# Flamingo block on one chip: first heads' forward pieces moved into the preparation stage, key stores on ScalarE's queue

## The chip, the cores and the metric

The kernel runs on all 8 cores of one Trainium2 chip, each core on its own share of the work, without talking to the others. The metric is the device time of the slowest core in microseconds (us). Engines are called PE (TensorE: matmuls), DVE (VectorE), ACT (ScalarE), POOL (GpSimd) and SyncE (it computes nothing and issues transfers). Each engine has a queue of instructions that it works through in order; engines wait for each other by counters (semaphores). A transfer (DMA) is issued by one of these queues and carried out by the core's 16 DMA engines.

## What is computed

Two gated layers; in each a cross attention of 256 queries per batch entry on 1601 context rows, then a mixture of experts. The change lies in the first cross attention (8 batch entries, 16 heads of width 8):

```
x = x + tanh(g_xattn[0]) * xattn0(layernorm(x), ctx, ctx, biases, pad_mask, attn_mask, Wq, bq, Wk, bk, Wv, bv, Wo, bo)
x = x + tanh(g_ffn[0])   * ffn0(layernorm(x))          # 8 experts, each takes its top tokens
x = x + tanh(g_xattn[1]) * xattn1(layernorm(x), ctx)   # layer norm, rotary positions, key lengths
x = x + tanh(g_ffn[1])   * ffn1(layernorm(x))          # 32 experts, 6 per token
# xattn0, per batch entry b and head h:
#   s = q[b,h] @ k[b,h].T * 8**-0.5 + masks   (256 x 1601)
#   out = softmax(s) @ v[b,h], then all heads @ Wo.T + bo
```

Every core computes xattn0 for all 8 batch entries and 16 heads (128 head steps) and takes its own entry later. Keys and queries are split into a high and a low float16 part, so that float16 matmuls carry float32 accuracy.

## The kernel before

**Preparation (`prepare0`).** For each batch entry nb the context, transposed (128 x 1664 float32, 832 KB), is loaded into one of three buffers (`load`, L250). PE multiplies it by the key weights in four column pieces (`keys`, L327), ACT adds the bias and writes the high half to a staging buffer `kst` (L385), DVE writes the low half (L422), and SyncE stores both to DRAM (`store_keys`, L260); ACT takes the values from PSUM into `w.values` (L372, L375). `kst` has two buffers, so ACT and DVE wait before batch nb until the store of batch nb - 2 has landed. Beside this run the layer norm of x, the queries (PE L351, L355; stored at L287), the clamping of the masks (DVE L430 to L434, POOL L492) and the statistics of the core's context (DVE L456 on, ACT's square root L406, a row stored at L316). The key loads of a head group read the stored keys of its batch back in another layout: `load_keys0` (L197) issues eight DMAs for a group of four heads, pieces j = 0 to 3 with 17 and with 8 rows, `load_queries0` (L205) two. There are three group buffers. Each attention group also needs constant key rows (L301) and a row of the padding mask (L293).

**Attention (`attend0`).** For head n, `forward` (L597) computes the scores with the queries on the partitions in eight pieces, `row_max` (L753) adds the mask and takes the maximum of each piece, `negative_max` (L762) joins them, and `give_max` (L543) writes the result into a row of the queries by two small DMAs. Then `cover` (L610: masks) and `score` (L625) compute the transposed scores with mask and maximum in them, ACT exponentiates (`exponent`, L709, four slots), and `weigh` (L640, L645) multiplies by the values. `ITERATIONS` runs from -4: in iteration it the forward pieces of head it + 4 are computed (`AHEAD0` = 3) beside the exponents of head it, so that in iterations -4 to -1 there are forward pieces alone. The order on every engine is the order of the code; the two stages are separate blocks, and the second begins when every engine is through with the first.

The order of SyncE's queue in the preparation is written out by hand; at its end stand

```python
load(7); ctx load; store_keys(5)
sp.wait_ge(rows_stored, 16 * 5)       # L308: queries, padding row
sp.wait_ge(const_loaded, ...)         # L309: constant key rows among them
sp.wait_ge(keys_stored[0], 32)        # L310: batch 0's keys
load_keys0(sp, w, 0); load_queries0(sp, w, 0)
store_keys(6); store_keys(7)
```

## Time and profile before

| | us |
|---|---|
| median of 3 runs (lowest, highest) | 1114.75 (1112.34, 1128.33) |
| profiled execution | 1114.98 |
| span of the slowest core, cores 1 and 7 | 1113.1 |
| spans of the other cores | 1102.5 to 1111.2 |
| granted TensorE clock, mean of a core's span | 0.917 to 0.925 |
| busy in the slowest core: PE, DVE, ACT, POOL | 975.4, 896.6, 761.0, 221.4 |

Times in the profile count from the start of the span; the execution's own time is 1.9 above the span. The busy share of an engine is an average over stages. The stages here, read from the page's 40 slices and the time line: preparation until about 102, attention of layer 0 until about 716, then the rest. The clock is the share of 2.4 GHz that TensorE was granted (0.50 is 1.2 GHz). DMA share is the mean busy share of the 16 DMA engines. In the list of waits, a wait for several counters is put down to the one that came last by the profile.

### The profile page before, as it was taken

Reading aid. Unit: us, or ns where it says so; the run is one execution under the profiler, and the core shown is the slowest. Engines: PE = TensorE matmul, PEld = TensorE weight load, DVE = VectorE, ACT = ScalarE, POOL = GpSimd, SP = SyncE. Lnnn points to the kernel's source line nnn. Section 1 sums busy time; section 2 is a strip of 40 time slices with the busy share of each in tenths; the row PEclk is TensorE's granted clock in tenths of the full one; section 3 lists DMA queues with packets and bytes.
Section 4 is the critical chain, followed back from the end, with each engine's and each line's share of the span. In section 5 each row is a group of like instructions: output and inputs, shape, how many; then the busy total and the mean of one; then the engine's idle time right before and its main releaser. Section 6 shows DMA issues by size and latency. Waiting matters only on the chain. (4 is left out here: it accounts for less than half of the span.)

```text
span 1113.1 us, 28558 instructions; the slowest of 8 cores (1102.5 to 1113.1 us)
## 1 busy us (share of the span) xinstructions
PE 975.4 (88%) x10912; PEld 465.2 (42%) x10912; DVE 896.6 (81%) x3121; ACT 761.0 (68%) x1079; POOL 221.4 (20%) x193
## 2 busy tenths in 40 slices
PE   5746999999999999999999999987364688999967
PEld 3533333333333333333333333326243455556646
DVE  6615999999999999999999999927798677775316
ACT  3423599999999999999999999982250154444432
POOL 2003001121000000000000000001343178788830
PEclk9877799999999999999999999997566599999979
DMA  7893111211111111111111111001700302212010
GB/s 204 216 290 133 24 40 38 54 38 40 33 23 27 23 25 25 22 28 23 26 25 25 25 24 27 9 2 52 257 1 0 74 21 56 62 29 51 2 52 7
DMA packets 81254, 59.31 MB, mean 53 GB/s; under 512 B 44580, under 2 KB 72694, under 8 KB 80733
## 3 DMA queue, kind: packets, MB, share of 16 engines
q1 hardware_dynamic: 81117, 57.48, 20.1%
q8 instruction: 87, 1.43, 0.5%
q14 instruction: 50, 0.41, 0.1%
HBM read 40.74 MB, written 9.09 MB: 45 GB/s over the span
## 5 line engine op out<-in xcount | busy, mean ns | idle before, releaser
L709 ACT ACTIVATE a_probs<-psS 128x1024 f32<-128x1024 f32 (+2 forms) x512 | 428.3, 862 | 43.2 <-PE psS L625 40.2
L753 DVE CUSTOM_DVE_ANT_0 a_junk<-psT,a_mask 128x384 f16<-128x384 f32 (+1 forms) x683 | 372.2, 571 | 8.6 <-PE psT L597 8.4
L640 PE MATMUL psX<-a_probs,a_values 128*9 128x256 f32 x3072 | 237.7, 381 | 1.4 <-ACT a_probs L709 1.4
L625 PE MATMUL psS<-a_queries,a_keys 64*128 64x256 f16 x1664 | 214.7, 274 | 1.6 <-ACT psS L717 0.8
L597 PE MATMUL psT<-a_keys,a_queries 64*128 64x384 f16 (+1 forms) x683 | 205.7, 344 | 0.8 <-DVE a_top L753 0.4
L753 DVE CUSTOM_DVE_ANT_0 a_junk<-psX,a_mask 128x384 f16<-128x384 f32 (+1 forms) x341 | 194.4, 570 | 4.7 <-PE psX L597 4.6
L610 PE MATMUL psS<-a_mask_t,a_stack 128*64 128x512 f16 (+1 forms) x1024 | 146.5, 366 | 0.4 <-ACT a_probs L709 0.3
L717 ACT COPY psS<-a_filling 128x1024 f32<-128x1024 f32 x128 | 130.3, 1018 | 9.0 <-PE psS L662 5.0
L597 PE MATMUL psX<-a_keys,a_queries 64*128 64x384 f16 (+1 forms) x341 | 117.1, 344 | 1.6 <-DMA a_keys<-a_kd 1.5
L768 DVE COPY psS<-a_filling 128x512 f32<-128x512 f32 x128 | 88.9, 695 | 20.3 <-ACT a_probs L709 19.6
L597 PEld LDWEIGHTS psT<-a_keys,a_queries 64*128 64x128 f16 x683 | 59.5, 94 | 97.6 <-issue 51.8
L625 PEld LDWEIGHTS psS<-a_queries,a_keys 64*128 64x128 f16 x1664 | 75.0, 94 | 58.4 <-issue 40.8
L1187 POOL MEMSET r_ones<- 128x128 f16 x1 | 0.2, 204 | 488.9 <-POOLq L826 488.9
L1730 ACT ACTIVATE a_probs<-psS 128x1024 f32<-128x1024 f32 (+1 forms) x56 | 54.0, 964 | 58.3 <-PE psS L1609 58.3
L753 DVE DVE_READ_ACCUMULATOR2_ANT a_top<- 128x1 f32 x1024 | 84.5, 83 | 0.0
L640 PEld LDWEIGHTS psX<-a_probs,a_values 128*9 128x9 f32 x3072 | 46.8, 88 | 86.6 <-issue 52.7
L610 PEld LDWEIGHTS psS<-a_mask_t,a_stack 128*64 128x64 f16 x1024 | 36.1, 108 | 84.4 <-ACT a_probs L709 71.4
L1634 PE MATMUL psX<-a_probs,a_values 128*64 128x256 f32 x416 | 59.0, 403 | 0.0
L1965 POOL TENSOR_TENSOR a_acc<-a_acc,a_probs 128x512 f32<-128x512 f32 x40 | 50.8, 1269 | 22.3 <-ACT a_probs L1730 19.5
L1609 PE MATMUL psS<-a_both 64*128 64x256 f16 x624 | 49.8, 274 | 5.0 <-ACT a_probs L1730 4.7
L597 PEld LDWEIGHTS psX<-a_keys,a_queries 64*128 64x128 f16 x341 | 32.0, 94 | 49.7 <-issue 26.3
L1967 POOL TENSOR_TENSOR a_acc<-a_acc,a_probs 128x512 f32<-128x512 f32 x40 | 50.8, 1270 | 3.1
(392 smaller groups left out, 1353.5 us busy)
## 6 DMA issues: line engine op xcount, KB each, us to landing
a_kd<-p_kst SPq DMA_DIRECT2D x16, 416.0 KB, 9.9
p_ctxT<-in_ctx_t SPq DMA_DIRECT2D x6, 832.0 KB, 11.5
a_keys<-a_kd SPq DMA_DIRECT2D x96, 51.0 KB
a_both<-a_made_first SPq DMA_DIRECT2D x32, 132.0 KB, 2.4
a_queries<-a_lowest SPq DMA_DIRECT2D x256, 0.5 KB, 2.1
a_queries<-a_qd SPq DMA_DIRECT2D x64, 52.0 KB
a_both<-a_made_last SPq DMA_DIRECT2D x32, 100.1 KB, 2.3
a_keys<-a_kd SPq DMA_DIRECT2D x96, 24.0 KB
```

The costliest lines, as they stand in the source:

```text
L597: nc.tensor.matmul(psA[p % 3][:, 0:PIECE[j]], tokens, keys[r, 4 * buf + hh, o:o + PIECE[j]], start=True, stop=True).then_inc(a_full, 1)
L610: nc.tensor.matmul(m.psS[64 * half:64 * half + 64, o:o + len(cs) * T], stack64[:, :], w.mask_t[:, at[0]:at[-1] + 1:step, :], start=True, s ...
L625: ins = nc.tensor.matmul(m.psS[:, o:o + T], keys[r, 4 * buf + hh, key_cols(cs[x])], queries[r, buf, hh, :], start=False, stop=True, skip_g ...
L640: ins = nc.tensor.matmul(psO[o:o + VW, :], w.values[:, b, PROB_ORDER[at], h, :], probs[:, n % 2, at, :], start=(sl == 2), stop=False, skip ...
L709: nc.scalar.activation(dst, slot_chunks0(sl), ACT.Exp).then_inc(exp_done, 1)
L717: nc.scalar.copy(slot_chunks0(1), w.filling[:, 0:len(SLOT_ORDER[1]), :]).then_inc(filled[1], 1)
L753: nc.vector.tensor_tensor_reduce(junk[:, (8 * n + i) % 3, 0:PIECE[j]], psA[(8 * n + i) % 3][:, 0:PIECE[j]], mask[:, t, PIECE_AT[j]:PIECE_A ...
L768: nc.vector.tensor_copy(slot_chunks0(3), w.filling[:, len(SLOT_ORDER[1]):, :]).then_inc(filled[3], 1)
L1634: ins = nc.tensor.matmul(w.sums[64 * hd:64 * hd + 64, :], w.values[:, n % 2, c, 64 * hd:64 * hd + 64], w.probs[:, k % RING1, 2 * hd + x, : ...
L1730: nc.scalar.activation(dst, src, ACT.Exp).then_inc(exp_done, 1)
L1965: nc.gpsimd.tensor_tensor(acc, acc, src[:, :, 0, :], ALU.add).then_inc(sum_step, 1)
L1967: nc.gpsimd.tensor_tensor(acc, acc, src[:, :, 1, :], ALU.add).then_inc(sum_done, 1)
```

## The change

- **Early pieces.** The 32 forward pieces, row maxima and four joined maxima of heads 0 to 3 (group 0, `EARLY0` = 4) run in the preparation, in batches 5, 6 and 7: one piece behind each key matmul, and up to two behind the values of each of the first three quarters, one behind the fourth. They use two of the PSUM banks that the values used; the values alternate between the other two from batch 5 on. SyncE loads groups 0 and 1 in this stage and gives the four maxima. `ITERATIONS` starts at 0.
- **Stores.** Key and query stores are issued by ACT, behind the values of the batch. The staging has four buffers; two of them lie in the buffer of the raw mask, used once both mask rounds are through. ACT waits for all key stores before the first exponent.
- **Order on SyncE.** All masks and the filling are loaded early, key rows ahead of load 4, group 0 right behind load 5 and ahead of load 6; group 1 behind load 7.
- **Constants.** 21 constants come in three packed DMAs and one of its own instead of one each.
- **Small moves.** ACT's Tanh goes from the end of the stage to batch 3; the statistics' square root goes to batch 7; the statistics are split over batches 6 and 7.

The functions `forward0`, `row_max0`, `negative_max0`, `give_max0` are those of the attention, now outside of it; `forward0` is shown, with its new banks and waits.

```diff
+PACKS = dict(
+    key_pack=[("wk0", (P,)), ("wv0", (P,)), ("bk0", (1,))],
+    query_pack=[("ident", (P,)), ("wq0", (P,)), ("bq0", (1,)), ("lows", (1,))],
+    later_pack=[("below", (P,)), ("ones", (P,)), ("wo0", (P,)), ("bo0", (E,)), ("earlier", (GR, GR)), ("weight8", (X0,)),
+                ("scanreset", (OWN * X1,)), ("earlier_tiles", (OWN, NT)), ("gates", (4,)), ("bv0", (1,)), ("ln_g", (1,)),
+                ("ln_b", (1,)), ("fold0", (D0 + 1,))])
+KEY_BUFFER = [0, 1, 0, 1, 2, 3, 0, 1]
...
+EARLY0 = 4
+GROUP_LOADS = 16 * 10
...
+def piece_bank(m, p):
+    return m.psT[1 + p % 2] if p < 8 * EARLY0 else m.psT[p % 3]
+
+def forward0(nc, pe, m, w, n, i):
+    buf, hh, p = n // 4 % KEPT0, n % 4, 8 * n + i
+    if i == 0 and n % 4 == 0:
+        pe.wait_ge(w.group_loaded[buf], GROUP_LOADS * (n // 4 // KEPT0 + 1))
+    depth = 2 if p < 8 * EARLY0 else 3
+    if p >= depth:
+        pe.wait_ge(w.a_read, p - depth + 1)
+    t, j = i // 4, i % 4
+    r, o = slice(64 * (j % 2), 64 * (j % 2) + 64), j // 2 * BANK
+    half = w.queries[r, buf, hh, :].rearrange("p (s t) -> p s t", t=TT)[:, :, t]
+    nc.tensor.matmul(piece_bank(m, p)[:, 0:PIECE[j]], half, w.keys[r, 4 * buf + hh, o:o + PIECE[j]],
+                     start=True, stop=True).then_inc(w.a_full, 1)
...
+    TWO_BANKS = 5
+    def early_pieces(nb, q, beside_keys):
+        first = 11 * (nb - 5) + (q if beside_keys else 4 + 2 * q)
+        count = 1 if beside_keys else min(2, 7 - 2 * q)
+        return range(first, min(first + count, 8 * EARLY0)) if nb >= 5 else ()
...
+        spare = raw[:, :, :, :].rearrange("p r k t -> p (r k t)").bitcast(F16)
+        kst += [spare[:, i * 2 * KW:(i + 1) * 2 * KW].rearrange("p (a c) -> p a c", a=2) for i in range(2)]
...
                 load(0)
-                for name in KEY_CONSTS:
-                    sp.dma_start(m.loaded[name], m.source[name]).then_inc(const_loaded, 16)
+                sp.dma_start(m.packs["key_pack"][:, :], dram["key_pack"]).then_inc(const_loaded, 16)
                 for half in range(2):
                     tiles = slice(half * NT // 2, (half + 1) * NT // 2)
                     sp.dma_start(m.x[:, tiles, :], dram["x"][:, tiles, :]).then_inc(x_loaded[half], 16)
-                for name in FIRST_CONSTS:
-                    sp.dma_start(m.loaded[name], m.source[name]).then_inc(first_loaded, 16)
+                sp.dma_start(m.packs["query_pack"][:, :], dram["query_pack"]).then_inc(first_loaded, 16)
                 load(1)
                 load_mask(0)
-                store_keys(0)
+                load_mask(1)
                 load(3)
+                sp.dma_start(w.filling[:, :, :], dram["mask_fill"]).then_inc(attn_loaded, 16)
                 load(2)
-                for name in LATER_CONSTS:
-                    sp.dma_start(m.loaded[name], m.source[name]).then_inc(later_loaded, 16)
                 sp.dma_start(pad8[:, :], dram["pad"]).then_inc(later_loaded, 16)
+                sp.dma_start(m.packs["later_pack"][:, :], dram["later_pack"]).then_inc(later_loaded, 16)
+                sp.dma_start(w.stack64[:, :], dram["stack"]).then_inc(later_loaded, 16)
                 sp.dma_start(w.qd[PAD_ROW:AUG:MAX_ROW - PAD_ROW, :, :], dram["query_rows"].unsqueeze(1).to_broadcast([2, H, TOK])
                              ).then_inc(rows_stored, 16)
-                load_mask(1)
-                store_keys(1)
-                load(4)
-                sp.dma_start(w.attn_mask[:, 0, :], dram["attn_mask"][:, 0, :]).then_inc(attn_loaded, 16)
-                sp.wait_ge(q_lo, 4)
-                for row, part in ((0, 0), (D0, 0), (AGAIN, 1)):
-                    sp.dma_start(w.qd[row:row + D0, :, :].rearrange("d h t -> (d h) t"),
-                                 qst[:, part, :]).then_inc(rows_stored, 16)
-                store_keys(2)
-                load(5)
-                sp.dma_start(w.attn_mask[:, 1, :], dram["attn_mask"][:, 1, :]).then_inc(attn_loaded, 16)
-                sp.wait_ge(padded, 1)
-                sp.dma_start(w.kd[:, PAD_ROW, :, :], pad16[:, :].unsqueeze(1).to_broadcast([B, H, KW])
-                             ).then_inc(rows_stored, 16)
-                store_keys(3)
-                load(6)
-                sp.dma_start(w.filling[:, :, :], dram["mask_fill"]).then_inc(attn_loaded, 16)
                 sp.wait_ge(mask_step, ZEROED)
                 for j in range(4):
                     p0, c0, n = 64 * (j % 2), j // 2 * BANK, BANK if j == 0 else PIECE[j]
                     sp.dma_start(w.keys[p0 + MAX_ROW:p0 + MAX_ROW + 1, :, c0:c0 + n],
                                  dram["key_rows"][j:j + 1, 0:n].unsqueeze(1).to_broadcast([1, KEPT0 * 4, n])
                                  ).then_inc(const_loaded, 16)
-                store_keys(4)
+                load(4)
+                for t in range(TT):
+                    sp.dma_start(w.attn_mask[:, t, :], dram["attn_mask"][:, t, :]).then_inc(attn_loaded, 16)
+                sp.wait_ge(mask_step, ZEROED + 3 * MASK_ROUNDS + 1)
+                sp.dma_start(w.kd[:, PAD_ROW, :, :], pad16[:, :].unsqueeze(1).to_broadcast([B, H, KW])
+                             ).then_inc(rows_stored, 16)
+                load(5)
+                sp.wait_ge(rows_stored, 16 * 5)
+                sp.wait_ge(const_loaded, 16 * 5)
+                sp.wait_ge(keys_stored[0], 32)
+                load_queries0(sp, w, 0)
+                load_keys0(sp, w, 0)
+                load(6)
+                sp.dma_start(ctx[:, :, :], dram["ctx"]).then_inc(ctx_loaded, 16)
                 load(7)
-                sp.dma_start(ctx[:, :, :], dram["ctx"]).then_inc(ctx_loaded, 16)
-                store_keys(5)
-                sp.wait_ge(rows_stored, 16 * 5)
-                sp.wait_ge(const_loaded, 16 * (len(KEY_CONSTS) + 4))
-                sp.wait_ge(keys_stored[0], 32)
-                load_keys0(sp, w, 0)
-                load_queries0(sp, w, 0)
-                store_keys(6)
-                store_keys(7)
+                load_queries0(sp, w, 1)
+                load_keys0(sp, w, 1)
+                for n in range(EARLY0):
+                    give_max0(sp, w, n)
...
+                        early_forwards(early_pieces(nb, q, True))
+                def early_forwards(pieces):
+                    for p in pieces:
+                        if p == 0:
+                            pe.wait_ge(v_taken, 4 * TWO_BANKS)
+                        forward0(nc, pe, m, w, p // 8, p % 8)
...
+                def store_keys(nb):
+                    act.wait_ge(keys_lo, 4 * nb + 4)
+                    for part in range(2):
+                        act.dma_start(w.kd[nb, D0 * part:D0 * (part + 1), :, :].rearrange("d h c -> (d h) c"),
+                                      kst[KEY_BUFFER[nb]][:, part, :]).then_inc(keys_stored[nb % 4], 16)
+                def store_queries():
+                    act.wait_ge(q_lo, 4)
+                    for row, part in ((0, 0), (D0, 0), (AGAIN, 1)):
+                        act.dma_start(w.qd[row:row + D0, :, :].rearrange("d h t -> (d h) t"),
+                                      qst[:, part, :]).then_inc(rows_stored, 16)
...
                 for nb in range(1, B):
                     keys(nb)
-                    take_values(nb)
-                    if nb == 6:
+                    if nb == B - 1:
                         act.wait_ge(ctx_step, 3)
                         nc.scalar.activation(m.var[:, 0:SC], m.var[:, 0:SC], ACT.Sqrt).then_inc(ctx_turn, 1)
+                    take_values(nb)
+                    if nb == 1:
+                        store_queries()
+                    store_keys(nb)
+                    if nb == 3:
+                        act.wait_ge(later_loaded, 16 * 3)
+                        nc.scalar.activation(m.gates[:, :], m.gates[:, :], ACT.Tanh).then_inc(s.tanh, 1)
...
+        ITERATIONS = range(HEADS + 2)
...
                 fill_first(0)
+                for i in range(4):
+                    act.wait_ge(w.keys_stored[i], 32 * (B // 4))
...
```

Three places show how the instructions move. First PE, from the keys of batch 5 on (`wk`, now part of `key_pack`, are the key weights, `p_xT` the context buffer of batch 5, `psS` the key banks, `a_keys` and `a_queries` the group buffers). Before:

```order
L327 MATMUL psS<-p_xT,wk 128x449
L327 MATMUL psS<-p_xT,wk 128x384 x3
L339 MATMUL psT<-wv,p_xT 128x128 x3
L339 MATMUL psT<-wv,p_xT 65x128
L339 MATMUL psT<-wv,p_xT 128x128 x3
L339 MATMUL psX<-wv,p_xT 128x128 x6
```

Now:

```order
L392 MATMUL psS<-p_xT,key_pack 128x449
L246 MATMUL psT<-a_keys,a_queries 128x449
L392 MATMUL psS<-p_xT,key_pack 128x384
L246 MATMUL psX<-a_keys,a_queries 128x384
L392 MATMUL psS<-p_xT,key_pack 128x384
L246 MATMUL psT<-a_keys,a_queries 128x384
L392 MATMUL psS<-p_xT,key_pack 128x384
L246 MATMUL psX<-a_keys,a_queries 128x384
L412 MATMUL psX<-key_pack,p_xT 128x128 x3
L412 MATMUL psX<-key_pack,p_xT 65x128
L246 MATMUL psT<-a_keys,a_queries 128x449
L246 MATMUL psX<-a_keys,a_queries 128x384
```

One forward piece stands behind each of the four key matmuls (the first pieces before the second key matmul), and two behind the values of a quarter; the same in batches 6 and 7.

Second, SyncE's queue around the loads of group 0 (`a_kd` the stored keys, `a_qd` the stored queries, `c_rows` the statistics row). Before, from load 7 to the next block:

```order
L250 DMA p_ctxT<-in_ctx_t 128x1664
L306 DMA xn<-in_ctx 128x1664
L260 DMA a_kd<-p_kst 128x1664 x2
L197 DMA a_keys<-a_kd 17x4x512
...
L197 DMA a_keys<-a_kd 8x4x384
L205 DMA a_queries<-a_qd 26x4x256 x2
L260 DMA a_kd<-p_kst 128x1664 x4
L316 DMA c_rows<-c_rows 26x128
L242 UNCONDITIONAL_BRANCH
```

Now, from load 4 on:

```order
L331 DMA p_ctxT<-in_ctx_t 128x1664
L363 DMA a_mask<-in_attn_mask 128x1664 x2
L365 DMA a_kd<-p_q 8x16x1664
L331 DMA p_xT<-in_ctx_t 128x1664
L226 DMA a_queries<-a_qd 26x4x256 x2
L218 DMA a_keys<-a_kd 17x4x512
L218 DMA a_keys<-a_kd 8x4x512
...
L218 DMA a_keys<-a_kd 8x4x384
L331 DMA p_ctxT<-in_ctx_t 128x1664
L374 DMA xn<-in_ctx 128x1664
L331 DMA p_ctxT<-in_ctx_t 128x1664
L226 DMA a_queries<-a_qd 26x4x256 x2
```

The ten loads of group 0 now stand between loads 5 and 6, behind the padding row's store, and ten more for group 1 behind load 7; the stores are gone from this queue.

Third, ACT from the keys of batch 7 to the first exponents. Before:

```order
L385 ACTIVATE p_kst<-psS,bk 128x384 x3
L372 COPY a_values<-psT 65x16x8
L375 COPY a_values<-psT 128x3x16x8 x2
L375 COPY a_values<-psX 128x3x16x8 x2
L408 COPY c_rows<-psS 26x128
L410 ACT_TABLE_LOAD
L410 ACTIVATE gates<-gates 128x4
L242 UNCONDITIONAL_BRANCH
L700 UNCONDITIONAL_BRANCH
L717 COPY psS<-a_filling 128x1024
L709 ACTIVATE a_probs<-psS 128x1024 x2
```

Now:

```order
L465 ACTIVATE p_kst<-psS,key_pack 128x384 x3
L499 ACT_TABLE_LOAD
L499 ACTIVATE var<-var 128x13
...
L451 COPY a_values<-psT 128x3x16x8
L471 DMA a_kd<-p_kst 128x1664 x2
L508 COPY c_rows<-psS 26x128
L323 UNCONDITIONAL_BRANCH
L792 UNCONDITIONAL_BRANCH
L809 COPY psS<-a_filling 128x1024
L801 ACT_TABLE_LOAD
L801 ACTIVATE a_probs<-psS 128x1024 x2
```

The table load for the Tanh is gone from here; one stands before the square root and one before the first exponent, and two stores are issued behind the values.

## Rows read from the trace of the kernel before

**Rows 1.** stretches of core 1: length, busy us per engine (instructions), clock, DMA share, GB/s

```profile
24.00:28.00 4.00, 4.00 (x12) 1.93 (x11) 2.25 (x3) 1.44 (x3) 2.26 (x2) 1.00 0.01 3
32.00:40.00 8.00, 7.93 (x43) 5.78 (x43) 7.63 (x9) 5.52 (x12) 0.00 (x0) 1.00 0.44 76
40.00:80.00 40.00, 20.57 (x98) 14.72 (x97) 10.96 (x15) 11.08 (x27) 0.00 (x0) 0.76 1.00 288
88.00:92.00 4.00, 4.00 (x22) 2.83 (x21) 3.72 (x27) 0.48 (x1) 0.00 (x0) 1.00 0.12 43
92.00:98.00 6.00, 1.90 (x16) 1.52 (x14) 2.51 (x7) 5.44 (x13) 0.00 (x0) 1.00 0.12 36
102.00:122.21 20.21, 18.24 (x49) 4.15 (x50) 18.16 (x73) 1.02 (x2) 5.09 (x2) 0.50 0.18 51
122.21:716.00 593.79, 593.39 (x7612) 222.15 (x7608) 577.37 (x2186) 555.21 (x756) 20.09 (x35) 0.99 0.13 29
```

**Rows 2.** ACT's waits until 100 us: waiter, releaser, total us, times, longest

```profile
ACT p_kst L385 <- DMA a_kd<-p_kst: 28.9, 3, 13.0
```

**Rows 3.** time line of SyncE: start, us, line, operation, count

```profile
43.92 2.15 SPq L293 DMA_DIRECT2D a_kd<-p_pad  x1
...
56.69 4.92 SPq L301 DMA_DIRECT2D a_keys<-in_key_rows  x4
...
82.72 13.88 SPq L197 DMA_DIRECT2D a_keys<-a_kd  x8
96.64 0.90 SPq L205 DMA_DIRECT2D a_queries<-a_qd  x2
...
100.23 1.12 SPq L316 DMA_DIRECT2D c_rows<-c_rows  x1
...
103.00 3.97 SPq L197 DMA_DIRECT2D a_keys<-a_kd  x4
```

**Rows 4.** time line of DVE: keys of batch 6, first and last of 32 maxima

```profile
84.94 2.26 DVE L422 SCALAR_TENSOR_TENSOR p_kst<-psS,bk,p_kst 128x449 f16<-128x449 f32 x4 [6.90 <-ACT p_kst L385]
...
103.49 0.63 DVE L753 CUSTOM_DVE_ANT_0 a_junk<-psT,a_mask 128x449 f16<-128x449 f32 x1 [0.90 <-PE psT L597]
...
119.05 0.56 DVE L753 CUSTOM_DVE_ANT_0 a_junk<-psT,a_mask 128x384 f16<-128x384 f32 x1
```

**Rows 5.** time line of ACT: end of the preparation, first exponents

```profile
96.03 1.28 ACT L410 ACT_TABLE_LOAD   x1
97.33 0.20 ACT L410 ACTIVATE gates<-gates 128x4 f32<-128x4 f32 x1
...
122.21 1.94 ACT L709 ACTIVATE a_probs<-psS 128x1024 f32<-128x1024 f32 x2 [18.19 <-PE psS L625]
```

**Rows 6.** time line of PE: keys and values of batches, opening, first cover

```profile
79.77 5.36 PE L327 MATMUL psS<-p_ctxT,wk 128*128 128x449 f32 x8 [5.75 <-DMA p_ctxT<-in_ctx_t]
...
87.87 2.85 PE L327 MATMUL psS<-p_ctxT,wk 128*128 128x449 f32 x8
...
92.12 1.50 PE L339 MATMUL psX<-wv,p_ctxT 128*128 128x128 f32 x12
...
101.96 1.01 PE L662 MATMUL psS<-a_mask_t 128*128 128x512 f16 x2 [6.23 <-PEq L242]
...
120.24 1.07 PE L610 MATMUL psS<-a_mask_t,a_stack 128*64 128x512 f16 x4
```

**Rows 7.** SyncE's waits from 60 to 84 us

```profile
SPq L310 <- DMA a_kd<-p_kst: 3.4, 1, 3.4
```

**Rows 8.** DMAs issued 42.98 to 43.9, and 97 to 100: count, KB, median us to landing

```profile
p_xT<-in_ctx_t SPq DMA_DIRECT2D x1, 832.0 KB, 22.2
a_mask<-in_attn_mask SPq DMA_DIRECT2D x1, 832.0 KB, 23.8
...
a_kd<-p_kst SPq DMA_DIRECT2D x4, 416.0 KB, 5.0
```

267 lines of the change are left out of this document (137 added, 130 removed).

## The prediction

> **What bounds the kernel now.** I read the spans of the cores first, in the profile's head: 1102.5 to 1113.1 us, at nearly the same clock everywhere. So the metric is set by the core whose preparation is longest, and I work on core 1 (1113.1). Second, the table by stretches, where the reader should see three regimes [rows 1]. From 40 to 80 us the DMA engines are full (share 1.00) while PE works half the time and DVE a quarter. From 102.00 to 122.21 PE runs at the lower clock level and ACT does 1.02 us of work: this is the head start of four heads. From 122.21 on, PE, DVE and ACT are all above 93% busy. The third view, the list of waits, says who is late in the first regime: ACT stands 28.9 us in three waits before the keys of batches 3, 4 and 5, the longest 13.0, each time until a key store has left the staging buffer [rows 2]: with two buffers, compute waits for transfers. Fourth, SyncE's rows in the time line show what ends the stage. ACT is through at 97.53 [rows 5], but SyncE issues the eight key loads of group 0 from 82.72 to 96.60, then queries, four stores and the statistics row, until 101.35, and only then does the next block begin [rows 3]. DVE then works through 32 row maxima without a gap worth naming, 103.49 to 119.61 [rows 4], and the first exponent starts at 122.21 [rows 5]. From there to the end are 990.9 us, which the change leaves as they are.
>
> **What can be saved, and what it costs.** The 32 pieces leave the stretch before the first exponent. What stays in it, at the lower clock level: the opening matmuls 1.01, three pieces at the 0.5 that DVE's pace gives, the cover 1.07 and the scores 0.90 (from the cover's end at 121.31 to the exponent) [rows 4 to 6], 4.5 us in all. The Tanh is moved ahead and the square root comes last, so ACT now loads its table once more just before the first exponent; the table load of before takes 1.28 and the function behind it starts at once (97.33) [rows 5]. That makes 5.8 us from the block's start to the first exponent in place of 20.3 (101.96 to 122.21): **a gain of 14.5**. By the Trainium skill ("ScalarE: Activation LUTs", What ACT_TABLE_LOAD costs) a switch costs 2.66 us with its drain; by that the gain would be 13.1. The row is of this kernel, I keep 1.28.
>
> Against it stands the stage itself, which I time step by step.
>
> *Transfers.* The same bytes move, plus group 1's loads. What changes is when DMA has nothing to do: before, it was idle from 24 to 28 us (share 0.01) and half idle from 32 to 40 (0.44, SyncE was issuing 14 small constants one by one) [rows 1]. Packing the constants, and bringing masks and filling earlier, fills these holes: 4 + 8 x 0.56 = 8.5 us.
>
> *When group 0 can be asked for.* Before, SyncE stood until 82.72 [rows 3, 7]. Its last 3.4 us of waiting are put down to a key store, but batch 0's store, which line 310 asks for, was made long ago; of the three conditions the last issued is the key rows (56.69 to 61.61), and I take these. Now they are issued near 30 us, so the last condition becomes the padding row's store: DVE's mask work of batch 2 and the conversion hold it to about 44.5, nearly where it was (43.92). Its landing has no row; the context load and mask just ahead of it took 22.2 and 23.8 us [rows 8], so before it landed between 67.3 and 82.7. I take 72.5, a little behind the mask, as it uses eight partitions only; minus the 8.5 us of holes is **64**.
>
> *How long the loads take.* Queries 0.90 and eight key loads 13.88 of issue, then about 2 to landing: 17, so **group 0 lands at 81**. Must it be 14? Behind a free queue four key loads were issued in 3.97 [rows 3], which would give 8 for eight; but the eight were slow even while the DMA share was 0.12 (92 to 98 us) [rows 1], so I stay with the 13.88. The Trainium skill ("DMA: Bandwidth & Descriptors", Why a DMA increments its semaphore by 16 and not by 1) says that the engines used are the largest number up to 16 that divides the outer dimensions: 17 rows then go through one engine. By that rule 14 stands whatever the traffic, by the short burst the sum would be 6 us lower.
>
> *What stands behind it.* On PE the first early piece sits behind the first key matmul of batch 5. Batch 5's context lands near 62 (65.2 before [rows 8], issued some 4 us later now, less the holes), so PE stands there some 18 us, and ACT and DVE behind it; load 6 stands behind the ten loads in SyncE's queue, but lands by 84, in time for batch 6. The three batches, which before ran in the shadow of transfers, are now in one row with the pieces. A batch on PE takes 5.75 at the full clock, from 87.87 to 93.62 [rows 6]; eleven pieces, estimated at 0.2 to 0.33 each, add 2.2 to 3.6. DVE needs 2.26 for the keys and 11 x 0.50 for maxima (16.1 us for 32), 7.8 in all [rows 4]. So PE bounds: 8.0 to 9.4, I take 9.0 with the hand-over between engines. Three batches are 27, less 0.7 for the matmul already done, plus 2.7 for the first microseconds at the lower level (the keys of a batch after a pause took 5.36 against 2.85 [rows 6]): **29, until 110**.
>
> *The tail.* ACT's last copies and two store issues about 1.8, the statistics row 1.12 and 0.6 to the next block [rows 3, 6]: 3.5. **The next block starts at 113.5 instead of 101.96, a loss of 11.6.** SyncE's new loads of group 1 and four pairs of maxima stand ahead of that row, but PE covers them: load 7 is issued near 79.5, the loads take 15 to 20, the maxima some 5 for four pairs, done near 105. If that cover goes it costs what they overrun (third case below). ACT's new wait for all key stores sits before the first exponent; the last store is issued near 111.5, and the last four of before took 5.0 to landing [rows 8], so it is down by 117, inside the 5.8. ACT's issues of queries and keys in batch 1 delay batch 2 by some us; what hides them is the same 18 us pause.
>
> Sum: -14.5 + 11.6 = **-2.9**. Profiled time 1114.98, so 1112.1; the median of the runs, 1114.75, lies 0.2 below the profiled one. **I predict 1112 us.**
>
> **The rivals.** *Forecast, 0.49:* the pieces are not beside the last batches, they hold them up: 1105 to 1118.
>
> *Transfers come sooner, 0.22.* For it: four buffers instead of two end ACT's three waits (28.9 us together [rows 2]), and if the padding store lands at 58 (the holes filled and no more than the 22.2 of its neighbour) and the loads need 8 to 14, group 0 is there at 70 to 74. Against it: with every issue on SyncE the engines were full from 40 to 80 us [rows 1], so they were not short of work there. Price: 7 to 11 sooner, batches at 8.3 give 2 more: 1099 to 1105. Everything hidden would be the transfers' own end: full share for 77 us, one batch of 9, tail 3.5, first exponent at 95 to 98, so 1088 to 1091; I give this end 0.04 of the 0.22.
>
> *SyncE's queue ends the stage, 0.17.* Group 1's ten loads are issued right behind load 6, the context and load 7, when DMA is full again. The key rows of before show such small loads under full DMA: issued by 61.61, they held SyncE until 82.72 [rows 3, 7]. If group 1 takes 25 to 30 us, the maxima are given near 113 to 116 and the block starts at 118 to 121: 4.5 to 7.5 more, 1117 to 1120. It decides if group 1's issue ends later than 105.
>
> *The clock stays low, 0.12, and the kernel becomes slower.* From 102.00 to 122.21 PE is busy 18.24 of 20.21 us and yet has 0.50, with these same pieces; in the batches it rose from the lower level (keys in 5.36 us at 79.77) to 1.00 by 88 [rows 1, 6]. The new stretch mixes the two, behind an 18 us pause. If it stays at 1.2 GHz a batch is about 2 x 5.75 + 11 x 0.4 = 15.9 instead of 9: 21 for three, less the 2.7 already counted: +18, 1130. It decides if the granted clock of the stretch from the first early piece to the last is under 0.6. Against it: the f32 matmuls are most of the mixture.
>
> **Numbers.** The prediction is the likeliest case's. Its own bounds (landing of group 0 at 77 to 86, batches 8.1 to 10) give 1105 to 1118; to leave out no more than 0.2 the range takes most of the second and third case and the near part of the fourth: **1098 to 1127**. A change under 2%, 22 us, is what a measurement of this kernel hardly tells from none. Faster by that needs 1092.5: only the end of the second case, 0.04. Slower by that needs 1137: low clock and a late queue together, 0.03. Within: 0.93.
>
> **What would show it.** In the profile of the changed kernel: DMA share near 1 from 8 to 60 us without the holes (if not, the 8.5 is wrong); on SyncE the first load of group 0's queries near 64, and some 14 us for the key loads; on PE one pause of 15 to 20 us between the first and second key matmul of batch 5, released by a load of a_keys; three batches of 9 to 10 us at clock 1.00 behind it; the next block at 113 to 114 and the first exponent 5.8 us later, with a table load of 1.28 before it; from there 991 us to the end. If PE's pause is missing and the block starts before 105, the second case is right; if the clock row reads 0.50 there, the fourth; if PE is through 5 us before the block starts, the third. What would make it wrong altogether is another stretch after the first exponent that differs from 991 by more than 3 us.

## The result, and the profile after

| | before | changed |
|---|---|---|
| median of 12 runs | 1113.91 | 1116.11 |
| profiled execution | 1114.98 | 1115.22 |
| spans of the 8 cores there | 1102.5 to 1113.1, mean 1108.3 | 1107.8 to 1113.4, mean 1110.3 |
| first exponent, core by core | 114.5 to 123.2, mean 119.2 | 118.6 to 120.9, mean 120.0 |

The ratio is 1.0022, 95% interval 1.0012 to 1.0032: the change makes the kernel slightly slower, by about 2.4 us, where the forecast was 2.9 us faster. In two later series of both kernels the ratio was 1.0082 (1.0054 to 1.0110) and 1.0089 (1.0053 to 1.0124), for a second reason that comes below. Executions in which a whole die ran at a clearly lower clock (up to 1231.5 us) are left out of the ratios.

Core 0 is now the slowest, and the one read here:

```profile
core 0: 1113.4 us, clock 0.916
```

SyncE's time line on that core (start, us, line, operation, count), which answers to [rows 3]:

```profile
45.92 0.31 SPq L365 DMA_DIRECT2D a_kd<-p_q  x1
...
59.93 0.75 SPq L226 DMA_DIRECT2D a_queries<-a_qd  x2
60.72 10.61 SPq L218 DMA_DIRECT2D a_keys<-a_kd  x8
71.37 0.63 SPq L331 DMA_DIRECT2D p_ctxT<-in_ctx_t  x1
```

Group 0 is asked for at 59.93 in place of 82.72, load 6 only behind it, at 71.37. TensorE's time line, batches 5 to 7, against [rows 6]:

```profile
69.45 0.92 PE L392 MATMUL psS<-p_xT,key_pack 128*128 128x449 f32 x2
78.64 0.53 PE L246 MATMUL psT<-a_keys,a_queries 64*128 64x449 f16 x1 [8.27 <-DMA a_keys<-a_kd]
...
89.81 1.02 PE L392 MATMUL psS<-p_ctxT,key_pack 128*128 128x449 f32 x2
...
100.11 1.02 PE L392 MATMUL psS<-p_ctxT,key_pack 128*128 128x449 f32 x2
```

PE pauses 8.27 us for group 0 behind the first key matmul of batch 5; from the first piece to batch 6 are 11.2 us, batch 6 takes 10.3, and batch 7 lasts until the turn of the statistics at 113.09. ScalarE's time line at the seam, against [rows 5], and three stretches (columns as in [rows 1]):

```profile
118.68 1.28 ACT L801 ACT_TABLE_LOAD   x1 [1.39 <-PE psS L717]
119.98 1.94 ACT L801 ACTIVATE a_probs<-psS 128x1024 f32<-128x1024 f32 x2
```

```profile
78.60:110.00 31.40, 29.08 (x119) 14.39 (x120) 25.07 (x98) 13.07 (x26) 0.00 (x0) 0.93 0.30 100
110.00:113.00 3.00, 3.00 (x14) 2.27 (x14) 2.01 (x11) 0.48 (x1) 0.00 (x0) 0.56 0.00 0
119.98:744.50 624.52, 621.25 (x7971) 231.31 (x7971) 590.59 (x2226) 584.62 (x795) 20.64 (x36) 0.99 0.13 27
```

From the first piece to 110 us PE is busy 29.08 of 31.40 us at a clock of 0.93: the pieces no longer fill idle time, they make the row of matmuls longer. The next block starts at 115.2, the first exponent 4.75 later.

### The profile page after: what moved, and what is told of

It is laid out like the page before. It is cut to its first block and busy times, and to the rows that moved or that the text cites. A ratio compares the mean times of both kernels' runs of the same rounds, so it can differ in the third digit from the quotient of the medians.

```text
span 1113.4 us, 28549 instructions; the slowest of 8 cores (1107.8 to 1113.4 us)
## 1 busy us (share of the span) xinstructions
PE 978.9 (88%) x10912; PEld 468.1 (42%) x10912; DVE 898.0 (81%) x3123; ACT 765.6 (69%) x1081; POOL 221.8 (20%) x194
## 5 line engine op out<-in xcount | busy, mean ns | idle before, releaser
L246 PE MATMUL psT<-a_keys,a_queries 64*128 64x384 f16 (+1 forms) x677 | 201.9, 340 | 10.0 <-DMA a_keys<-a_kd 8.3
L254 DVE CUSTOM_DVE_ANT_0 a_junk<-psX,a_mask 128x384 f16<-128x384 f32 (+1 forms) x347 | 197.9, 570 | 6.3 <-PE psX L246 5.8
```

The source lines that it names most:

```text
L246: nc.tensor.matmul(piece_bank(m, p)[:, 0:PIECE[j]], half, w.keys[r, 4 * buf + hh, o:o + PIECE[j]], start=True, stop=True).then_inc(w.a_ful ...
L254: nc.vector.tensor_tensor_reduce(w.junk[:, p % 3, 0:PIECE[j]], piece_bank(m, p)[:, 0:PIECE[j]], w.attn_mask[:, t, PIECE_AT[j]:PIECE_AT[j] ...
```

## The experiments

Times of whole runs depend here on the slowest of eight cores, so the cores' own spans are used as well. "Undisturbed cores" are those with a mean granted clock of 0.912 or more; what the others have is shown in the second part. Runs with the same letter were made on one chip, the other letters on others, and each time the kernel before ran beside them; all differences are to it. The standard errors of the means are 0.2 to 0.5 us (0.8 for f3). "Pairs at 0.81" counts the core pairs 0 and 1, 2 and 3, 4 and 5, 6 and 7 of all executions.

| run | what | ratio to before (95%) | mean of undisturbed cores, against before | pairs at 0.81 |
|---|---|---|---|---|
| e1 | before again | 1.0002 (0.9969 to 1.0035) | -0.3 | 7 of 44 |
| e2 | no early pieces | 1.0070 (1.0047 to 1.0093) | -0.1 | 12 of 24 |
| e3 | pieces don't wait for group 0 | 1.0019 (0.9995 to 1.0043) | -3.9 | 18 of 46 |
| e4 | two heads, from batch 6 | 1.0076 (1.0053 to 1.0100) | +3.6 | 8 of 24 |
| f1 | changed kernel | 1.0082 (1.0054 to 1.0110) | +2.5 | 21 of 46 |
| f2 | pieces in batches 6 and 7 | 1.0077 (1.0051 to 1.0103) | +4.5 | 13 of 24 |
| f3 | padding rows on GpSimd | 1.0085 (1.0050 to 1.0120) | +2.3 | 15 of 22 |
| f4 | f2, f3, filling late | 1.0062 (1.0038 to 1.0087) | +2.3 | 11 of 46 |
| g1 | changed, with filler | 0.9993 (0.9960 to 1.0026) | +3.9 | 0 of 46 |
| g2 | e2, filler, keys stored first | 0.9993 (0.9948 to 1.0038) | +1.0 | 2 of 42 |
| g3 | f2, filler, load 6 first, keys stored first | 1.0022 (0.9979 to 1.0064) | +2.7 | 3 of 46 |
| g4 | before with packs | 0.9986 (0.9951 to 1.0021) | -6.7 | 18 of 46 |
| h1 | before with packs and filler | 0.9920 (0.9894 to 0.9947) | -8.2 | 1 of 46 |
| h2 | h1, stores on ScalarE's queue | 0.9937 (0.9914 to 0.9960) | -6.1 | 0 of 42 |
| h3 | e2, filler, group 0 behind load 7 | 0.9925 (0.9893 to 0.9957) | -7.2 | 4 of 48 |
| h4 | changed kernel | 1.0089 (1.0053 to 1.0124) | +2.3 | 16 of 36 |

### First part: where the time of the undisturbed cores goes

**e1, the kernel before again**, with no edit.

> The kernel before, unchanged, so that the spans of its eight cores are known from more executions than the one profiled. Theory (the prediction's baseline was wrong: it compared with core 1, the slowest of one execution): the cores' first exponents lie 6 to 9 us apart again, their mean near 119.2 us, the mean span of the cores is 1108 to 1109 us, and which core is slowest changes from execution to execution. Rival (core 1 is the kernel's slow core, and what it gains the kernel gains): core 1 or core 7 is slowest in nearly every execution, by 1.5 us or more over the third.

Measured: first exponents from 114.3 to 121.5, mean 117.9; in the profiled execution core 4 is slowest, and over 75 executions of the kernel before without a disturbed core every core is the slowest at times (core 7 14 times, core 1 13, core 2 4). The theory holds: that core 1 is the slowest in the execution of [rows 1 to 8] is a draw, and not the kernel.

**e2, the change without the early pieces.**

```diff
-EARLY0 = 4
+EARLY0 = 0
 ...
-    TWO_BANKS = 5
+    TWO_BANKS = B
 ...
-                load_queries0(sp, w, 1)
-                load_keys0(sp, w, 1)
 ...
-        ITERATIONS = range(HEADS + 2)
+        ITERATIONS = range(-AHEAD0 - 1, HEADS + 2)
```

> The changed kernel with the early pieces alone undone: 32 forward pieces and row maxima again stand in four iterations ahead of head 0, group 1 is loaded there; packed constants, the four key buffers, the stores on ScalarE's queue and the new place of group 0's loads stay. Theory (the pieces cost the stage as much as the block saves; VectorE is busy with them in either place): the batches 5 to 7 take 6 to 9 us each, the block starts at 93 to 97 us, the first exponent follows 20 us later at 114 to 117, and the run is 2 to 5 us faster than the changed kernel, 1111 to 1114 us. Rival (the new order of SyncE's queue costs, loads 6 and 7 standing behind 10 loads of group 0): block at 102 us or later, first exponent at 121 or later, run 1117 us or more.

Measured: block at 97.2 to 101.3, the first exponent at 118.2 to 122.0, mean 120.0; six cores of that execution stood at 0.81, and the two others, 4 and 5, have the exponent at 118.2 and 118.9. Undisturbed cores are 2.6 us better than f1's (each against the kernel before on its own chip), so the pieces cost; but both theories miss in part, since the rest of the change gives nothing either. TensorE on core 4 shows why: first e2, the keys of batches 6 and 7, then h3, where the loads stand in another order, the keys of batches 5 and 6 (those of 7 start at 76.28):

```profile
81.51 4.87 PE L390 MATMUL psS<-p_ctxT,key_pack 128*128 128x449 f32 x8 [13.79 <-DMA p_ctxT<-in_ctx_t]
...
89.12 2.85 PE L390 MATMUL psS<-p_ctxT,key_pack 128*128 128x449 f32 x8
```

```profile
65.11 2.85 PE L390 MATMUL psS<-p_xT,key_pack 128*128 128x449 f32 x8
...
70.70 2.85 PE L390 MATMUL psS<-p_ctxT,key_pack 128*128 128x449 f32 x8
```

PE stands 13.79 us for load 6. The changed kernel has the same late load, but there the pause for group 0 lies in front of it.

**e3, pieces that needn't wait for group 0.** They read the third group's buffers, which hold cleared data; heads 0 to 3 get wrong maxima.

```diff
-    buf, hh, p = n // 4 % KEPT0, n % 4, 8 * n + i
-    if i == 0 and n % 4 == 0:
+    buf, hh, p = n // 4 % KEPT0 if n >= EARLY0 else 2, n % 4, 8 * n + i
+    if i == 0 and n % 4 == 0 and n >= EARLY0:
```

> The changed kernel with the early pieces reading the third group's cleared buffers, which no load of this stage writes, so that they need not wait for group 0 (heads 0 to 3 get wrong maxima; everything else is computed as before). SyncE waits for group 0 before it gives the maxima. Theory (TensorE's pause for group 0, 8.3 us ahead of the first piece in the profile, is on the path to the stage's end): the block starts 8 to 12 us sooner, at 103 to 107 us, and the run is 7 to 11 us faster, 1105 to 1109 us. Rival (the pause is hidden, since load 6 landed at 80.5 us and load 7 at 85.1 and pace the batches anyway): the block starts 0 to 3 us sooner and the run is 1113 to 1116 us.

Measured: block 5.9 us sooner (mean 109.9 against 115.8), between the theory and the rival; undisturbed cores at 1103.4; of the two executions in which no core stood at 0.81 the times are 1109.5 and 1109.6. The pause is on the path, but not all of it comes back, as TensorE of core 0 shows: the pause moves to load 6.

```profile
62.12 0.36 PE L246 MATMUL psT<-a_keys,a_queries 64*128 64x449 f16 x1
...
78.86 1.86 PE L393 MATMUL psS<-p_ctxT,key_pack 128*128 128x449 f32 x2 [7.44 <-DMA p_ctxT<-in_ctx_t]
```

**e4, sixteen pieces from batch 6 on**, two iterations ahead of head 0.

```diff
-EARLY0 = 4
+EARLY0 = 2
 ...
-    TWO_BANKS = 5
+    TWO_BANKS = 6
 ...
-        first = 11 * (nb - 5) + (q if beside_keys else 4 + 2 * q)
+        first = 11 * (nb - TWO_BANKS) + (q if beside_keys else 4 + 2 * q)
 ...
-        ITERATIONS = range(HEADS + 2)
+        ITERATIONS = range(EARLY0 - AHEAD0 - 1, HEADS + 2)
```

> The changed kernel with 16 early pieces (heads 0 and 1) in batches 6 and 7 in place of 32 in batches 5 to 7; heads 2 and 3 have two iterations ahead of head 0; group 1 is still loaded in the stage. Theory (the pause for group 0 is what the pieces of batch 5 cost): batch 5 takes 6 to 9 us, the block starts at 101 to 105 us, the first exponent comes 13 us later at 114 to 118, and the run is 2 to 6 us faster than the changed kernel, 1110 to 1114 us. Rival (VectorE's time for the pieces is the whole cost, in whichever place): what the stage gains the block loses, first exponent at 119 to 121, run within 1 us of 1116.

Measured: first piece at 82 to 86, block at 106 to 111, first exponent at 119 to 124, and +3.6 us where the changed kernel has +2.5. The theory falls: the rival, which gives no gain, is nearer, and the place of the pause is wrong, since batch 6 waits for load 6 as in e2.

**f1 and h4, the changed kernel again.**

> The changed kernel, unchanged, on the same chip and in the same rounds as the three others. Cores are compared by their own spans: in the last runs some pairs of cores kept a granted clock of 0.81 from about 30 to 185 us and were 8 to 9 us longer for it, in the kernel before too, and these cores are left out of the means. Theory (the early pieces cost the mean core about 3 us, since the run without them had undisturbed cores of 1107.2 us): mean span of the undisturbed cores 1110 to 1111 us against 1107 for the kernel before on this chip. Rival (the 3 us are a difference between chips): both means within 1 us of each other.

> The changed kernel unchanged, on the chip of the three others. Mean span of undisturbed cores 1110 to 1111.5 us as in its two series so far, with the level 0.81 in a quarter to a half of the pairs (21 of 46 in the last series), and 3 to 4 us over the kernel before on undisturbed cores. Rival: the cost on undisturbed cores was a matter of chips, and both lie within 1 us here.

Measured: +2.5 and +2.3 us on undisturbed cores, so the cost is the kernel's and not the chip's; first exponents of such cores at 118.8 to 121.8. The rivals fall; the 3 to 4 us forecast for h4 were too many.

**f2, the pieces in batches 6 and 7.**

```diff
-    TWO_BANKS = 5
+    TWO_BANKS = 6
 ...
-        first = 11 * (nb - 5) + (q if beside_keys else 4 + 2 * q)
-        count = 1 if beside_keys else min(2, 7 - 2 * q)
-        return range(first, min(first + count, 8 * EARLY0)) if nb >= 5 else ()
+        first = 16 * (nb - TWO_BANKS) + (2 * q if beside_keys else 8 + 2 * q)
+        return range(first, first + 2) if nb >= TWO_BANKS else ()
```

> The changed kernel with the 32 early pieces in batches 6 and 7, 16 each, in place of 11, 11 and 10 in batches 5 to 7; batch 5 takes its values through four banks as the batches before it. Theory (the pause in batch 5 for group 0 is the loss; TensorE and VectorE do batch 5 in the time in which they waited): batch 5 ends before 79 us, the block starts at 107 to 110 us, mean span of undisturbed cores 5 to 7 us shorter than the changed kernel's, 1104 to 1106 us. Rival (VectorE or the two banks limit 16 pieces beside 4 key pieces to 17 us a batch or more): block at 113 us or later and a mean span within 2 us of the changed kernel's.

Measured: block at 115.5 to 121.0, undisturbed cores 2 us worse than f1's. Batch 5 is indeed done early, and then TensorE waits for load 6 (core 0):

```profile
83.50 1.86 PE L391 MATMUL psS<-p_ctxT,key_pack 128*128 128x449 f32 x2 [11.23 <-DMA p_ctxT<-in_ctx_t]
```

My theory falls: group 0 was the first of two late transfers, and the second hangs on the queue of the first.

**f3, the padding rows on GpSimd.**

```diff
-                        nc.vector.tensor_scalar(pad16[:, :], pad8[:, :], -1.0, None, ALU.mult).then_inc(mask_step, 1)
 ...
+                pool.wait_ge(q_lo, 4)
 ...
+                nc.gpsimd.tensor_scalar(pad16[:, :], pad8[:, :], -1.0, None, ALU.mult).then_inc(cleared, 1)
```

> The changed kernel with the padding rows converted on GpSimd behind its last query piece, in place of on VectorE behind both mask rounds, so that their store (asked at 45.9 us in the profile, landed 60.2, the last that group 0's loads wait for) can be asked at about 36. Theory (that store is what group 0 waits for): group 0 is asked at 50 to 54 us in place of 59.9 and its first piece comes at 70 to 73 in place of 78.6; block 5 to 8 us sooner, mean span of undisturbed cores 1103 to 1106 us. Rival (the loads of the DMA engines between 36 and 52 us, which are full, decide when the stores land, whatever is asked first; the key store of batch 1 also landed only at 60.3): group 0 asked at 58 us or later, mean span within 2 us of the changed kernel's.

Measured: on core 0 the store is asked at 38.79, 7.1 us sooner, and group 0 at 56.36, 3.6 sooner; over the cores 55.9 to 61.1, mean 58.9 against 60.0 in f1. The mean span did not move (16 undisturbed cores only, the weakest of the means). The rival is nearer: the stores land late whatever is asked first.

**f4, f2 and f3 together and the filling's load behind load 7.**

> The changed kernel with the pieces in batches 6 and 7, the padding rows on GpSimd, and the load of the filling (0.79 MB, before load 2 so far) behind load 7, where the DMA engines are at a third to a half of their time. Theory (group 0's arrival was the limit, and with it gone VectorE's time for keys and pieces is): block at 103 to 107 us, mean span of undisturbed cores 1101 to 1104 us, fastest run 1106 to 1108 and under the kernel before. Rival (the transfers of the batches themselves, each 0.85 MB in and 0.85 MB out, pace batches 3 to 7): block at 107 to 110 us, no gain over the late pieces alone.

Measured: block at 114.0 to 119.6, +2.3 us, that is 2.2 better than f2 and no better than f1. The theory falls with f2's; which of the two additions gives the 2.2 was not separated.

**g3, load 6 ahead of group 0's loads, with f2's places, keys stored first, filler.**

```diff
                 load(5)
+                load(6)
                 sp.wait_ge(rows_stored, 16 * 5)
 ...
                 load_keys0(sp, w, 0)
-                load(6)
```

> All 32 early pieces in batches 6 and 7 as before, now with load 6 ahead of the loads of group 0, batch 1's keys stored ahead of the queries, and the filler. The last run of the late pieces lost to the changed kernel by 2 us on undisturbed cores since batch 6 waited for load 6 (first piece at 84 to 86 us), which SyncE asks for behind ten loads of group 0. Theory (that queue is the limit there): first piece at 76 to 80 us, block at 108 to 112, mean span of undisturbed cores 1103 to 1107 us. Rival (16 pieces, 4 key products and 12 value products cost TensorE and VectorE 16 us or more a batch, wherever they start): first piece at 76 to 80 but block at 113 or later, mean span within 2 us of the changed kernel's 1111.

Measured: first piece at 81.5 to 83.9, block at 113.5 to 115.4, +2.7 us. From the first piece to the block are 32 us on the mean core; less the 2.1 from the turn of the statistics to the block (113.09 to 115.2 in the changed kernel) that is 30 for two batches, 15 a batch. The block is where the rival put it, though the first piece is later than both said. This gives the pieces' price: in h3, above, a batch without pieces takes 5.6 us when its data are there, so 32 pieces cost 30 - 11.2 = 18.8 us here, and in the changed kernel 113.09 - 78.64 - 3 x 5.6 = 17.7. Outside the stage the same pieces took 20.3 - 4.75 = 15.5. The two prices in the stage are estimates: they hold also what DVE's statistics and the low clock of the last batch cost there.

**g1 and g2, filler.** Six products, shown in the second part; g2 also has e2's edit and this:

```diff
+                    store_keys(nb)
                     if nb == 1:
                         store_queries()
-                    store_keys(nb)
```

> The rest of the change without the early pieces, with the same filler, and with ScalarE storing batch 1's keys ahead of the queries (behind them it landed at 60.3 us, and batch 3 waited 18 us for its buffer; in the kernel before it landed at 47.4). Theory (of the rest of the change this order is what takes back the gain): batch 3 starts at 48 to 54 us in place of 60, the block at 90 to 95 us in place of 99, the first exponent at 111 to 115; mean span of undisturbed cores 1100 to 1104 us, and a run of 1105 to 1109 us that is faster than the kernel before. Rival (the DMA engines, full from 36 to 52 us, set the batches in any order): block at 97 us or later, mean span within 1.5 us of the kernel before.

Measured: batch 3's keys start at 45.3 on core 0 (in the changed kernel 60.1), and nothing comes of it: block at 95.9 to 98.9, +1.0 us. The rival holds. Against g1, on the same chip, the pieces are worth +2.9 us (3.9 - 1.0), as in f1 against e2.

**g4 and h1, the kernel before with the packed constants alone, without and with filler.**

```diff
-                for name in KEY_CONSTS:
-                    sp.dma_start(m.loaded[name], m.source[name]).then_inc(const_loaded, 16)
+                sp.dma_start(m.packs["key_pack"][:, :], dram["key_pack"]).then_inc(const_loaded, 16)
```

> The kernel before with the packed constants alone: three loads and one small one in place of 21. Theory of the clock (with the packs TensorE has its weights at once, does batch 0 early and then stands idle for 3 to 5 us for the normalised x, and the level 0.81 follows from that): the idle time of 3 us or more is there, and a quarter to a half of the pairs show 0.81, against 14 of 192 core executions of the kernel before. Rival (the level comes from another part of the change, the stores on ScalarE's queue or the order of the loads): fewer than 1 pair in 8 shows it. Of the time both theories expect little on undisturbed cores: SyncE issues 17 loads fewer, block 0 to 3 us sooner.

> The kernel before with the packed constants and the six filling products, nothing else of the change. Theory (the packs take 6 to 7 us off the preparation, as the undisturbed cores of the last run showed, 1099.9 against 1106.6 us, and the filler keeps the clock up so that no pair falls to 0.81): 0.81 in at most 1 pair of 8, mean span of undisturbed cores 1099 to 1101 us, median run 1105 to 1109 us, faster than both kernels. Rival (the filler's 5 us of TensorE delay the query stage and take back the packs' gain; or the 0.81 comes back): mean span 1104 or more, or median 1113 or more.

Measured: the packs take 6.7 and 8.2 us off the undisturbed cores, more than the 0 to 3 expected; block at 87.0 to 95.4 with the filler. The stretch from 32 to 40 us of core 0 of g4, against [rows 1]:

```profile
32.00:40.00 8.00, 7.35 (x45) 5.61 (x44) 7.93 (x10) 6.04 (x14) 0.00 (x0) 1.00 0.96 267
```

DMA share 0.96 and 267 GB/s, where it was 0.44 and 76 on core 1 and 0.59 and 132 on core 0. On core 0 that is 8 x 0.37 = 3.0 us of transfer time; where the rest of the 6.7 comes from stays open. The hole from 24 to 28 us stays for the most part (0.18 on core 0 of g4). h1 has a median of 1105.95 us, ratio 0.992 (0.9894 to 0.9947): **0.8% faster than the kernel before**, and 21 us below the changed kernel on the same chip (h4, 1127.42), with two key buffers, the stores on SyncE and the four leading iterations as before.

**h2, the stores moved to ScalarE's queue on top of h1.**

```diff
-                store_keys(1)
 ...
+                    if nb == 1:
+                        store_queries()
+                    store_keys(nb)
```

> The same, with the stores of keys and queries moved from SyncE's queue to ScalarE's as the change has them (the queries ahead of batch 1's keys), two key buffers as before; SyncE issues group 0's loads behind load 7 and the context, as before. Theory A (the stores on ScalarE's queue, behind its copies and with the queries first, are what takes back the packs' 7 us in the changed kernel): block 4 to 8 us later than without it, mean span of undisturbed cores 1104 to 1108 us. Theory B (it is the place of group 0's loads ahead of loads 6 and 7): mean span within 1.5 us of the packs alone with the filler.

**h3, group 0's loads behind load 7, without early pieces.**

```diff
                 load(5)
+                load(6)
+                sp.dma_start(ctx[:, :, :], dram["ctx"]).then_inc(ctx_loaded, 16)
+                load(7)
                 sp.wait_ge(rows_stored, 16 * 5)
```

> The change without early pieces (with the filler, queries still stored ahead of batch 1's keys, four key buffers), and with group 0's ten loads moved behind load 6, the context and load 7. Theory B (those loads stood 10 to 14 us in SyncE's queue ahead of load 6 and so held batches 6 and 7): block 4 to 7 us sooner than in the run without early pieces (99 us), mean span of undisturbed cores 1100 to 1104 us. Theory A (the stores on ScalarE's queue are the loss): mean span within 1.5 us of 1107.

Measured: h2 lies about 2 us over h1: less than theory A wanted and more than theory B allowed. h3 lies at -7.2 where e2 is at -0.1, with the block at 84.5 to 89.0 on all cores, sooner than theory B said: the place of ten small loads is worth 7 us. h3 differs from e2 by the filler too, but g2, which has the filler and differs from h3 in the order of the loads and of two stores, lies at +1.0. Theory B of h3 holds and carries nearly all. (In h3 group 0 then comes late for the block, first piece at 89.6 to 94.8, which takes back part.)

### Second part: the clock of pairs of cores

f1, the time line by stretches, core 0 and then core 4 of one execution (columns as in [rows 1]; the third last is the granted clock):

```profile
30.00:40.00 10.00, 9.89 (x55) 7.96 (x54) 7.63 (x10) 5.95 (x15) 1.45 (x2) 0.81 0.85 236
130.00:180.00 50.00, 50.00 (x557) 16.86 (x553) 42.74 (x158) 40.81 (x53) 3.08 (x5) 0.79 0.13 28
```

```profile
30.00:40.00 10.00, 9.24 (x57) 7.23 (x56) 9.90 (x13) 6.46 (x17) 0.41 (x1) 1.00 0.92 303
130.00:180.00 50.00, 50.00 (x644) 18.78 (x644) 48.75 (x185) 47.08 (x66) 3.08 (x5) 1.00 0.16 33
```

The same program, but core 0 has 0.81 where core 4 has 1.00, and does 557 matmuls in 50 us against 644. Two shorter stretches of core 0 show where the level begins:

```profile
24.50:27.00 2.50, 2.50 (x7) 1.14 (x6) 1.50 (x2) 1.11 (x2) 0.57 (x1) 1.00 1.03 421
28.00:30.00 2.00, 2.00 (x6) 1.11 (x5) 1.19 (x2) 1.03 (x2) 1.53 (x2) 0.81 0.49 94
```

The clock of such a core first rises to 1.00, like that of the others, holds it for 3 to 6 us and falls to 0.81 at 27 to 30 us; it comes back to 1.00 near 190. It falls on cores 0 and 1, 2 and 3, 4 and 5 or 6 and 7 together. In f1 the first to the last exponent takes 631.4 to 632.3 us on these cores and 625.2 on the others, and their spans are 8.6 us longer on average (7 to 13 in the series with many such cores). A run lasts as long as its slowest core, so one such pair sets its time. Counted by the mean clock of their cores (which may misplace a few), all series of the kernel before together have 46 of 478 pairs so; those with packs and without filler (e2 to f4, g4, h4) 132 of 314. In the first series of the changed kernel it was none of 42, which is why its ratio is the smallest; there all eight cores had 0.81 only from about 30 to 47 us.

**g1, six products into TensorE's idle time.**

```diff
+                pe.wait_ge(v_taken, 1)
+                for _ in range(6):
+                    nc.tensor.matmul(w.banks[0][:, 0:2 * P], m.wk0[:, :], m.packs["key_pack"][:, 0:2 * P], start=True, stop=True)
                 for q in range(4):
                     pe.wait_ge(normed, q + 1)
```

> The changed kernel with six more matrix products of 128x256 between the values of batch 0 and the turning of x, where TensorE stood idle for 3 to 5 us; they go into a bank that the next step overwrites, so they change nothing of the result. What they test: in the last runs a pair of cores (0 and 1, 2 and 3, 4 and 5, 6 and 7) often stood at a granted clock of 0.81 from the rise behind that idle time (24 to 28 us) to about 185 us and was 8 to 9 us longer for it; of the changed kernel's 96 core executions 46, of the kernel before's 192 only 14. Theory (the level comes with a rise of the clock out of an idle time that both cores of a pair have together): without the idle time the clock does not fall ahead of 24 us, at most 1 pair in 8 shows 0.81, and the median is at 1115 to 1117 us in place of 1126. Rival (the level is the chip's and its moment's and has nothing to do with that idle time): a third of the pairs or more show it, median 1123 or more.

Measured: none of 46 pairs, median 1115.87. On the same chip g4, packs without filler, had 18 of 46; on the next one h4 had 16 of 36 and h1 to h3, all with filler, 5 of 136. TensorE's time line of g4's core 2 (which stood at 0.81) and of h1's core 0:

```profile
19.14 2.14 PE L363 MATMUL psT<-query_pack,xn 128*128 128x128 f32 x8 [3.08 <-DVE xn L87]
```

```profile
18.51 4.24 PE L361 MATMUL psT<-key_pack 128*128 128x256 f32 x12 [2.29 <-ACT a_values L390]
```

With the packs TensorE has its weights sooner, is done with batch 0 and stands 1.6 to 6.1 us for the normalised x; in the kernel before it was 0 to 2.9. But the second row shows that the filler does not take the idle time away: it stands behind a wait for the values' copies, 2.0 to 2.9 us on the cores of g1 and up to 4.2 in h3. The clock falls there as well, on core 0 of h1 for instance:

```profile
20.00:22.00 2.00, 2.00 (x6) 1.64 (x5) 2.00 (x9) 0.00 (x0) 0.00 (x0) 0.50 0.95 176
```

So the count of the theory came true and its mechanism did not: the clock falls ahead of 24 us and rises again with the filler too, and the level doesn't follow. What the runs show is that with the six products the level is rare (0 to 4 pairs a series) on two chips on which kernels without them had 16 and 18. No two runs on one chip differ by the filler alone, and the first series of the changed kernel, without filler, had no such pair, so chip or moment counts as well. That both cores of a pair have to rise together is not shown either: in the profiled executions of all these runs the cores of every pair at 0.81 started batch 1 within 1.2 us of each other, but pairs as close stayed at 1.00 as well.

## Why the prediction was wrong

1. **The step that failed is the base of the sum**: "the metric is set by the core whose preparation is longest, and I work on core 1". The sum compares the changed kernel with a first exponent at 122.21. The mean core had it at 119.2 in that same execution (117.9 in e1), and has it at 120.0 after. The forecast of 119.3 for the changed kernel came within 0.7 us; the 122.21 that it was held against was the wrong base. So the -2.9 is what the latest core gains from the cores being evened out (8.7 us between the first and the last before, 2.3 after), and not what the kernel gains. A run's time is the latest core of preparation and rest together, the rest varies from core to core too (986 to 992 us from the first exponent to the end), and over f1's executions the evening out is worth little: standard deviation of a core's span 3.3 us before, 2.6 after, while the mean rises by 2.5. The closeness of the 119.3 is itself luck, a sum of misses: group 0 lands 2.4 sooner than forecast, the batches take 5.5 more, the tail 1.4 less, and block to exponent 1.05 less.
2. *What can be saved*: 5.8 us forecast from block to exponent, 4.75 measured with the table load of 1.28 in it. Near, 1.05 too many; the row held, and the price of 2.66 us in the Trainium skill ("ScalarE: Activation LUTs", What ACT_TABLE_LOAD costs) did not show here: the load took 1.28 and the exponent started 0.02 later (119.98).
3. *Transfers* and *when group 0 can be asked for*: 59.93 for 64, the padding store 14 us to landing. The hole from 24 to 28 us is filled (share 0.99 on core 0), the one from 32 to 40 rose to 0.82, but as much came back elsewhere: from 52 to 72 us, while SyncE waits and then issues small loads, the DMA share is 0.55, which is 9 us without work.
4. *How long the loads take*: 10.61 for 13.88 of issue, landing at 78.6 for 81. The rule of one engine for 17 rows in the Trainium skill ("DMA: Bandwidth & Descriptors", Why a DMA increments its semaphore by 16 and not by 1) agrees with the rows so far as the loads are slow with free DMA engines: 10.61 us at a share of 0.43, and 17.17 for group 1 at 0.54. That their time stands whatever the traffic, as the prediction worked out from it, the rows don't bear out: it goes from 10.61 to 17.17, and four loads took 2.75 at 116 us.
5. *What stands behind it*: a term mis-sized, 34.5 us for 29. The pause was 8.3 and not 18 us, since batch 5 itself was late: batch 3 waited 18.0 us for a key store that stood behind the query stores in ScalarE's queue (in g2 the wait is 4.5 us, and the block comes at 97.5 on the mean core, about where e2's undisturbed cores have it). Batches of 9.0 were 11.2, 10.3 and 13.0; in the last one DVE has 2.6 us of moments and 1.0 of aggregates ahead of pieces, and the clock falls to 0.56 from 110. "Load 6 lands by 84, in time" was right only because of the pause; it is the wait behind the wait (e2, e3, f2), and no case of mine had it.
6. *The 991 us that the change leaves as they are*: on core 0 993.4, on the mean core 1.2 us more than before, of which 1.0 up to the last exponent. The first iterations now do their whole work at the low clock: head 2 starts 5.2 to 6.9 us behind head 1 where it was 4.8 to 6.0, and by head 8 the cores are about 1 us behind. On core 0 the clock reached 1.00 some 1.5 us behind the first exponent before, and 7 us behind it now.
7. Of the rivals, *transfers come sooner* had the packs' gain right, but not that the order of the loads would spend it; *SyncE's queue ends the stage* named the queue and the wrong end of it (group 1 in place of load 6); *the clock stays low* looked at the batches, where it is 0.93, and not at a third level, which all cores had from about 30 to 47 us in the first series and pairs of cores from 28 to 190 in the later ones.

The account on undisturbed cores, each term from a pair of runs: packs and the other parts without pieces, with group 0 behind load 7, -7.2 (h3); group 0's loads ahead of load 6, +7.1 (e2 less h3); the pieces, +2.6 (f1 less e2). These three add up to f1's +2.5 by the way they are formed, and so prove nothing by their sum; what supports them is g1 less g2, on one chip (+2.9 for the pieces), and, across chips, g2 less h3 (+8.2 for the place of the loads and of two stores). The stores on ScalarE's queue cost about 2 of what the packs give (h2 less h1), which the other parts in h3 nearly make up. The pieces need group 0 early, so I count the 7 us as theirs too; with load 6 ahead of group 0 and the pieces in batches 6 and 7 (g3) the kernel is still at +2.7.

Open are the cause of the level 0.81, and whether some other order of the loads would let early pieces pay; by g3's price of 18.8 us for what takes 15.5 outside it would need pieces that TensorE doesn't do in a row with the batches.

## What to carry to other kernels

Before work is moved into a stage that looks idle, ask what the stage's engines would do if its transfers were on time: its idle time may be one badly placed transfer, and the moved work then costs its full price in a row. When a transfer is pulled forward, look at the queue behind it for what is due first. And compare a change on all cores: a sum made against the slowest core of one execution counts luck as gain.
